# Making z on ScalarE instead of VectorE in a fused decoder layer

**Trace summary.** One profiled execution on the slowest core, in us unless ns is written; L12 is line 12 of the kernel. 1 busy time (PEld: TensorE's weight loads), 2 busy tenths in 40 slices (PEclk: granted clock), 3 DMA queues, 4 the chain that ended last, 5 costly groups with the idle time before them and its releaser, 6 DMA issues.

```text
span 237.8 us, 4245 instructions
## 1 busy us (share of the span) xinstructions
PE 185.1 (78%) x1225; PEld 162.2 (68%) x1225; DVE 179.9 (76%) x552; ACT 111.9 (47%) x255; POOL 144.4 (61%) x245
## 2 busy tenths in 40 slices
PE   0788409494396979999989796999999999959621
PEld 0767407483395778889878685887888898959410
DVE  2357249768979996757999799897898877866663
ACT  2546475959054343523444426445265545455201
POOL 8431549990553871426659787886877668574620
PEclk9979956979569999999999999999999999999955
DMA  6999930000000007201000020110100101000000
GB/s 165 358 259 253 71 84 3 0 0 0 0 3 0 1 0 234 68 22 47 22 27 23 22 66 25 45 44 30 39 26 27 42 25 34 32 22 25 22 22 23
DMA packets 10142, 13.15 MB, mean 55 GB/s; under 512 B 1994, under 2 KB 9483, under 8 KB 9996
## 3 DMA queue, kind: packets, MB, share of 16 engines
q1 hardware_dynamic: 8200, 10.51, 17.2%
q0 software_dynamic: 832, 2.10, 2.8%
q10 hardware_dynamic: 1088, 0.27, 0.5%
HBM read 9.14 MB, written 3.74 MB: 54 GB/s over the span
## 4 chain that ended last, share of the span: by engine, by line
PE 43%; DVE 18%; POOL 10%; issue 10%; DMA 10%; ACT 5%; SPq 3%; POOLq 0%; DVEq 0%; ACTq 0%
DMA CT<-in_ctx_dram 10%; PE S_B L707 6%; PE S_B L709 6%; PE S_B L708 6%; PE O_B L707 5%; PE O_B L708 5%; PE O_B L709 5%; PE T_B L794 4%; DVE stats L872 2%; DVE PT_l L936 2%; DVE SC L959 2%; PE Q_B L841 2%; ACT Q_B L683 1%; PE Y_B L818 1%; DVE CT L1150 1%
## 5 line engine op out<-in xcount | busy, mean ns | idle before, releaser
L707 PE MATMUL O_B<-V,PT_h 128*128 128x258 f32 x136 | 40.9, 300 | 1.3 <-DVE PT_l L936 0.7
L708 PE MATMUL O_B<-V,PT_h 128*128 128x258 f32 x136 | 38.8, 285 | 0.0
L709 PE MATMUL O_B<-V,PT_l 128*128 128x258 f32 x136 | 38.4, 283 | 0.0
L454 POOL TENSOR_SCALAR ve<-mv 128x1 f32<-128x1 f32 (+1 forms) x34 | 6.7, 197 | 46.1 <-DVE mv L874 44.7
L644 ACT ACTIVATE PT_h<-T_B 128x512 fp32r<-128x512 f32 (+3 forms) x40 | 21.0, 532 | 27.7 <-PE T_B L794 27.5
L707 PE MATMUL S_B<-XT_h,GT_h 128*128 128x512 f32 (+3 forms) x80 | 30.8, 385 | 1.4 <-DVE GT_l L943 1.4
L959 DVE TENSOR_SCALAR_CACHE_REDUCE SC<-S_B,row_term 128x512 f32<-128x512 f32 (+3 forms) x40 | 26.0, 665 | 6.0 <-PE S_B L787 3.6
L708 PE MATMUL S_B<-XT_l,GT_h 128*128 128x512 f32 (+3 forms) x80 | 29.6, 369 | 0.0
L709 PE MATMUL S_B<-XT_h,GT_l 128*128 128x512 f32 (+3 forms) x80 | 29.5, 369 | 0.0
L662 ACT ACTIVATE SC<-SC,nmax 128x512 f32<-128x512 f32 (+3 forms) x40 | 25.5, 651 | 5.7 <-DVE top L967 5.7
L707 PEld LDWEIGHTS O_B<-V,PT_h 128*128 128x128 f32 x136 | 25.9, 190 | 2.4 <-DVE PT_l L936 2.2
(11 more groups left out here) (182 smaller groups left out, 513.2 us busy)
## 6 DMA issues: line engine op xcount, KB each, us to landing
CT<-in_ctx_dram SPq DMA_DIRECT2D x1, 2912.0 KB
out_dram<-X SPq DMA_DIRECT2D x16, 128.0 KB
X<-in_x_dram SPq DMA_DIRECT2D x3, 512.0 KB, 8.5
patch_table<-CT SPq DMA_DIRECT2D x1, 1456.0 KB
X<-in_x_dram SPq DMA_DIRECT2D x4, 128.0 KB, 2.9
CT<-in_ctx_dram SPq DMA_DIRECT2D x1, 286.0 KB
SC<-in_L_attn_Wq_dram ACTq DMA_DIRECT2D x1, 256.0 KB, 4.5
SC<-in_L_attn_Wk_dram SPq DMA_DIRECT2D x1, 256.0 KB, 4.6
```

The source lines that it names most:

```text
L707: pe.matmul(ps, st_h, mv_h, start=first, stop=False)
L708: pe.matmul(ps, st_h, mv_l, start=False, stop=False)
L709: return pe.matmul(ps, st_l, mv_h, start=False, stop=last)
```

**Starting point.**

- median of 3 runs: 241.36 us (240.58 to 242.0)
- profiled execution, its own time: 239.57 us
- span in the profile: 237.8 us
- TensorE busy: 185.1 us, 78%
- VectorE busy: 179.9 us, 76%, 552 instructions
- GpSimd busy: 144.4 us, 61%
- ScalarE busy: 111.9 us, 47%, 255 instructions
- the chain that ended last: TensorE 43%, VectorE 18%, GpSimd 10%, issue 10%, DMA 10%, ScalarE 5%

**Task.**

```python
x = x + attention(_layernorm(x))              # causal, softmax
x = x + xattn(_layernorm(x), ctx, lens)       # rmsnorm, W_in, a gathered row of the running patch table
x = x + ffn(_layernorm(x), kernel, s_in, s_k, bias)
def fp8_gemm_optimized(x, input_scale, kernel, kernel_scale):   # x is bf16 here
    x_q = (x.astype(jnp.float32) / s_in).astype(jnp.float8_e4m3fn)
    k_q = (kernel.astype(jnp.float32) / s_k).astype(jnp.float8_e4m3fn)
    y = jnp.dot(x_q.astype(jnp.float32), k_q.astype(jnp.float32), preferred_element_type=jnp.float32)
    return y * (s_in * s_k)
```

**Modification.** For every tile but the last, VectorE makes only `drop`, minus the mean times the reciprocal root, one value a row; ScalarE makes z from x with the root as scale and `drop` as bias, and then v from z as before. The greatest |z| is taken by VectorE in the step `bits`, between the two operations there, and its scaling comes after both. The last tile is as before, with a semaphore of its own. The positions of the steps are changed as well.

```diff
-TURNS = [10, 10, 10, 13, 7, 8, 14, 8, 10, 10, 9, 11, 10, 11, 11, 14]
+TURNS = [10, 10, 10, 13, 7, 8, 14, 8, 10, 10, 9, 11, 10, 12, 11, 17]
-AT = {'score': [0, 0.3, 1, 2.2], 'exp': [6.0, 8.8, 12.1, 12.5],
+AT = {'score': [0, 0.1, 1, 1.7], 'exp': [7.4, 8.7, 9.3, 12.2],
- 'turn_p': [11.5, 12.4, 13.7, 14.7], 'pv': [14.3, 15.9, 16.9, 17],
+ 'turn_p': [11.5, 12.4, 13.9, 14.7], 'pv': [14.6, 16.4, 17.8, 18],
- 'y': 19.6,  'bits': 29.0,  'ffn': 36.5,  'store': 36.6,  'gather': 7.9,
+ 'y': 20.1,  'bits': 28.9,  'ffn': 36.8,  'store': 37.3,  'gather': 7.8,
-AT_FIRST = {'score': [1], 'top': 4.1, 'exp': [8.5], 'turn_p': [15.3], 'pv': [20.7], 'attn_out': 24.9}
+AT_FIRST = {'score': [1], 'top': 5.7, 'exp': [7.9], 'turn_p': [16.2], 'pv': [20.4], 'attn_out': 24.7}
-BEHIND = [60, 57, 50, 47, 39, 37, 33, 25, 23, 17, 11, 8, 1, 0, 0, 3]
+BEHIND = [59, 57, 50, 46, 38, 37, 34, 25, 23, 17, 11, 8, 0, 0, 0, 2]
-FILLERS = [4, 4, 4, 2, 2, 1, 1]
+FILLERS = [5, 3, 5, 2, 1, 1, 1]
-FILL_FROM = 4.9
+FILL_FROM = 5.0
-SIDE = {'square': [4, 12.4], 'weigh': [24, 27], 'run': [21, 31.8], 'fix': [37.6, 53],
- 'quant': [1, 12], 'sum': [15.1, 22.8], 'count': [22.3, 41]}
+SIDE = {'square': [5, 12.5], 'weigh': [22, 22], 'run': [22, 32.6], 'fix': [35.2, 53],
+ 'quant': [5, 10], 'sum': [13.4, 24.2], 'count': [25.1, 40.8]}
@@ ScalarE
                 elif kind == "z" and a < TILES - TAIL:
+                    c = norm_cols(("x2", a, 0)).start
+                    act.wait_ge(drop_ready, a + 1)
+                    if a == 0:
+                        act.wait_ge(table_stored, 48)
+                    if a >= 2:
+                        act.wait_ge(z_ready_max, a - 1)
+                    act.activation(Z[:, a % 2, :], X[:, a, :], ACT.Identity, bias=drop[:, a % 2:a % 2 + 1],
+                                   scale=rs[:, c:c + 1]).then_inc(z_ready, 1)
                     act.wait_ge(z_ready, a + 1)
...
                     act.activation(VV[:, a % 2, :], Z[:, a % 2, :], ACT.Copy, scale=scl[:, 2:3]).then_inc(v_ready, 1)
@@ VectorE
                 elif kind == "z":
                     s = a % 2
+                    c = norm_cols(("x2", a, 0)).start
                     dve.wait_ge(rs_ready, norm_no[("x2", a, 0)] + 1)
-                    normed(Z[:, s, :], X[:, a, :], ("x2", a, 0), 0, z_ready)
-                    dve.wait_ge(z_ready, a + 1)
                     if a >= TILES - TAIL:
+                        normed(Z[:, s, :], X[:, a, :], ("x2", a, 0), 0, z_tail)
+                        dve.wait_ge(z_tail, a - (TILES - TAIL) + 1)
...
                     else:
-                        greatest_z(a)
+                        if a >= 2:
+                            dve.wait_ge(z_ready, a - 1)
+                        dve.scalar_tensor_tensor(drop[:, s:s + 1], mv[:, c, 0:1], -1.0, rs[:, c:c + 1], ALU.mult,
+                                                 ALU.mult).then_inc(drop_ready, 1)
@@ VectorE, bits
                     if a < TILES - TAIL:
-                        scaled_greatest_z(a)
+                        greatest_z(a)
                     dve.wait_ge(bits_ready, a + 1)
...
                     if a >= TILES - TAIL:
                         round_rows(dve, a)
                         greatest_z(a)
-                        scaled_greatest_z(a)
+                    scaled_greatest_z(a)
```

More of the change, by code:

```diff
@@ L25 @@
 T_BANKS = 2
-TURNS = [10, 10, 10, 13, 7, 8, 14, 8, 10, 10, 9, 11, 10, 11, 11, 14]
[L29 to L32, removed]
+TURNS = [10, 10, 10, 13, 7, 8, 14, 8, 10, 10, 9, 11, 10, 12, 11, 17]
+AT = {'score': [0, 0.1, 1, 1.7],
+ 'exp': [7.4, 8.7, 9.3, 12.2],
+ 'turn_p': [11.5, 12.4, 13.9, 14.7],
+ 'pv': [14.6, 16.4, 17.8, 18],
  'attn_out': 18.1,
- 'y': 19.6,
+ 'y': 20.1,
  'turn_y': 23.1,
@@ L38 @@
  'z': 27.9,
- 'bits': 29.0,
+ 'bits': 28.9,
  'turn_q': 35.1,
- 'ffn': 36.5,
- 'store': 36.6,
- 'gather': 7.9,
+ 'ffn': 36.8,
+ 'store': 37.3,
+ 'gather': 7.8,
  'top': 3.0}
-AT_FIRST = {'score': [1], 'top': 4.1, 'exp': [8.5], 'turn_p': [15.3], 'pv': [20.7], 'attn_out': 24.9}
-BEHIND = [60, 57, 50, 47, 39, 37, 33, 25, 23, 17, 11, 8, 1, 0, 0, 3]
-FILLERS = [4, 4, 4, 2, 2, 1, 1]
-FILL_FROM = 4.9
[L54 to L60, removed]
+AT_FIRST = {'score': [1], 'top': 5.7, 'exp': [7.9], 'turn_p': [16.2], 'pv': [20.4], 'attn_out': 24.7}
+BEHIND = [59, 57, 50, 46, 38, 37, 34, 25, 23, 17, 11, 8, 0, 0, 0, 2]
+FILLERS = [5, 3, 5, 2, 1, 1, 1]
+FILL_FROM = 5.0
+SIDE = {'square': [5, 12.5],
+ 'weigh': [22, 22],
+ 'run': [22, 32.6],
+ 'fix': [35.2, 53],
+ 'quant': [5, 10],
+ 'sum': [13.4, 24.2],
+ 'count': [25.1, 40.8]}
 TAIL = 1
@@ L248, in decoder_layer @@
         zmax = sb("zmax", [P, 2])
+        drop = sb("drop", [P, 2])
         nanf = sb("nanf", [P, 2, 2])
@@ L332, in decoder_layer @@
         z_ready_max = sem("z_ready_max")
+        drop_ready = sem("drop_ready")
+        z_tail = sem("z_tail")
         z_scaled = sem("z_scaled")
```

**Predicted.** It took the second half to be bound by TensorE first, VectorE second. The sum was 241.4 - 1.5 (better feeding) - 0.3 + 0.3 (longer way at the end), about 239.9 us, range 237.0 to 242.6.

**Outcome.** Run time went up by 2.1%.

| | before | after |
|---|---|---|
| median of 4 runs | 241.68 us (240.58 to 242.84) | 247.36 us (245.61 to 250.0) |
| profiled execution, span | 237.8 us | 243.8 us |
| TensorE busy | 185.1 us | 190.0 us |
| VectorE busy | 179.9 us | 175.1 us |
| ScalarE busy | 111.9 us | 121.3 us |

The ratio is 1.021 with an interval of 1.013 to 1.029: the change costs about 5.7 us (3 to 7 by the interval). The run of 250.0 us was a slow execution, at a granted TensorE clock of 0.90 against 0.91 to 0.93, and is not in the ratio. The work moved as planned (4.8 us off VectorE, 9.4 us onto ScalarE), and yet the kernel is slower. TensorE has 1225 matmuls in both; 4.2 of its 4.9 us more lie in the first 60 us (34.6 us busy before, 38.7 after), and tile 0 ends no later for it.

What follows compares the result with a forecast made beforehand.

Steps and rivals of the forecast that it cites:

- the new order "could give or take about a microsecond": Above all from 20 to 100 us: new order of turns, patch fix and first exponentials shifts the time about 1 us.
- the greatest size "only moves": In 15 tiles: the greatest size stays on VectorE and is only placed behind the bits operation.
- the longer way to v "is mostly hidden": Reciprocal root to v grows a third of a microsecond a tile, mostly hidden because several tiles are in flight.
- VectorE's saving: Over 15 tiles: about 0.35 us a tile, 5.3 us of VectorE time, of which 1.5 us shortens the kernel.
- The way to the slower side: On ScalarE, z waiting for its bias delays exponentials and PT copies; 0.2 us a tile, 243.5 us; slower: chance 0.20.
- the first 0.3 us that its sum takes off: The minus 0.3 us in the forecast sum, separate from the plus 0.3 us for the kernel's end.

Runs made afterwards that it cites:

- old code, whole front new: Kernel before with only the front's new positions (first tiles, fillers and their start, side work): 245.11 us against 240.9, ratio 1.019.
- new code, new order, front put back: Changed kernel with the old positions of first tiles, fillers and their start, and side work: 245.14 us, ratio 1.013.

**Why the prediction was wrong.**

The prediction was 239.9 us, 1.5 us faster; the kernel takes 247.4 us against 241.7.

**The main cause: both parts of the change cost time by themselves, the new order of the steps in the first half and the move of z in the second.** The old code in the new order takes 246.5 us against 241.5, 5.0 us more; the new code in the old order takes 250.3 us, 8.8 us more; together they cost 5.7 us. So the order alone is enough for most of the loss, and the move alone for more than all of it: in the new order the moved code is 2.9 us faster than in the old one.

Where each acts is seen from the operation that ends a tile's attention. Between tile 0 and tile 7 at most one tile has its z made; between tile 7 and tile 15 most of them have. Times in us, one profiled execution each:

| kernel | tile 0 to 7 | tile 7 to 15 |
|---|---|---|
| before | 58.1 | 106.3 |
| old code, only the fillers new | 60.7 | 107.8 |
| old code, whole front new | 63.7 | 106.2 |
| old code, new order | 61.5 | 109.5 |
| new code, old order | 58.2 | 115.4 |
| new code, new order, front put back | 57.9 | 110.9 |
| changed kernel | 61.4 | 109.3 |

The changed kernel loses 3.3 us up to tile 7. That is the order's doing, above all the fillers' (how many steps of the next groups' transposes and projections go into each turn): with the two filler lines alone the kernel before rises from 241.0 to 245.7 us. In the changed kernel transposes of x stand ahead of tile 1's product with V. TensorE waits 1.60 us for their rows, the product starts at 71.00 instead of 67.94 us, and the fourth tile ends its attention 3.4 us late, 24 us before the first z on ScalarE. From tile 7 to tile 15 it loses another 3.0 us. There the move costs 9.1 us in the old positions and the new positions cost 3.2 us with the old code, yet both together cost 3.0 us. The fillers alone move this column by 1.6 us, so differences of that size in it say little.

**Step that failed: the new order "could give or take about a microsecond".** It costs 5.0 us. It was sized without following the fillers through TensorE's queue, because neither TensorE nor VectorE is full from 20 to 100 us. That was the wrong reading: in that stretch TensorE's time is lost to waits in a fixed order, and a step that is put ahead of a ready one adds its own wait to what stands behind it. TensorE's busy time from 60 to 80 us went from 15.1 to 11.9 us.

**Step that failed: the greatest size "only moves", and the longer way to v "is mostly hidden".** The longer way was sized well where the bias is short: from the start of the bias to the bits operation (the one that reads v) one tile of the changed kernel took 1.42 us, against 1.06 us from the start of z before, and a third of a microsecond was forecast. Where the bias itself was slow it took 1.92 us in the run with the new code in the old order. But it was not hidden. The greatest size was the 0.42 us of work that VectorE did while ScalarE made v. Moved behind the bits operation alone, with z still on VectorE, it makes the kernel 3.3 us slower (244.2 against 240.9), and VectorE's waits for v grow from 1.5 to 5.5 us. An operation like the new z added to ScalarE ahead of v makes the kernel before 3.1 us slower, and added behind v 1.2 us slower, which the runs don't tell from zero. The gap can't be filled by a later bits step either: in the new code with the old order, with that step moved from position 29.0 to 30.2, the waits for v vanish and the time goes from 250.3 to 253.2 us.

**Step that held in size, in part by luck, but not in effect: VectorE's saving.** 5.3 us were forecast and 4.8 us of busy time measured (179.9 to 175.1). The bias took 272 ns on average and not 154, so that the two operations themselves save 508 - 272 = 236 ns a tile, 3.5 us; the rest comes from other operations whose lengths changed too. And VectorE's waits for v grew by 6.0 us (1.5 to 7.5), more than it saved, while TensorE was fed no better: from 100 to 180 us VectorE was busy 5.6 us less and TensorE 1.1 us less. The saving was taken to be worth 1.5 us; no run shows a gain from it.

The Trainium skill, page "Perfetto Trace Analysis", section "Optimizing Scalar/DVE Operations", says that work that either engine can do may be worth giving to ScalarE when VectorE is saturated. VectorE looked close to that here, 36.1 of 40 us from 140 to 180 us, and the measurement decides against it in this kernel. The same page says under "Optimization Strategy" to look for the gaps on the engine and for what each waits on; the 7.5 us before the bits operation are such gaps.

**The way to the slower side was named wrongly.** It was that z, waiting on ScalarE for its bias, holds back the exponentials and the copies of P. ScalarE stood 14.4 us ahead of z in the changed kernel, and had stood 22.9 us ahead of v before, so that wait did not grow. The stall was on VectorE, at the other end of the same handover. Two figures of the forecast don't come out of its terms: 0.2 us on each of 15 tiles are 3.0 us, which with its 239.9 us makes 242.9 and not 243.5, and the first 0.3 us that its sum takes off has no working. Neither changes the outcome.

**What stays open.** The two causes don't add. In the new order fewer tiles have no step between z and bits (five against eight of 15), which goes with fewer waits for v (7.5 against 10.7 us); which of the late positions makes the moved code cheaper was not tried. With the front's positions put back the changed kernel still takes 245.1 us, 3.6 us more than before, so that in the changed kernel the front is worth 2.2 us by the medians, less than the 4.2 us that it costs the old code. Nor do the parts of the move, 3.3 us for the greatest size and 3.1 us for the operation ahead of v, account for its 8.8 us. The slow bias, up to 0.5 us in a tile, is a candidate for some of the rest; no run takes it out.

**What to carry to other kernels.**

Before an operation goes to another engine, look at what its old engine does between giving the work away and needing the result back: taking away the 0.42 us that covered that gap cost 3.3 us here. Work on a half idle engine is cheapest where nothing waits for it: the same 0.6 us operation cost 1.2 us behind v, not told from zero, and 3.1 us ahead of it. When a change moves an operation and the order of the steps at once, run each alone, and walk the in-order queue of the busiest engine for any step that now stands ahead of ready work.

**What the runs showed of the hardware.**

The bias, one value a row, took 0.14 to 0.63 us on VectorE (median 0.16), with 154 ns expected. In the changed kernel each of the six long ones (0.29 us and more) started while a sum of two SBUF tiles ran on GpSimd, and ended 0.01 to 0.03 us behind it. Two pairs from the timeline of the changed kernel:

```profile
151.41 0.63 DVE L1027 SCALAR_TENSOR_TENSOR drop<-mv,rs 128x1 f32<-128x1 f32 x1
151.35 0.66 POOL L482 TENSOR_TENSOR CT<-CT,fb_b 128x256 bf16<-128x256 bf16 x1
...
125.38 0.55 DVE L1027 SCALAR_TENSOR_TENSOR drop<-mv,rs 128x1 f32<-128x1 f32 x1
125.18 0.73 POOL L462 TENSOR_TENSOR X<-X,CT 128x256 f32<-128x256 f32 x1
```

One that started at 129.42 us, just ahead of a GpSimd operation at 129.43, took 0.15 us. The Trainium skill, page "SBUF — State Buffer", section "SBUF: two separate sides", says that VectorE and GpSimd share a port pair that is locked for a whole instruction, by a VectorE operation with two SBUF inputs among others, and that the later one is blocked. The six long ones agree, and this operation has two SBUF inputs although it is only one column wide. That made the bias 272 ns on average and put up to 0.5 us more into the way to v.
